# Five instruction streams of a decoder layer on eight cores, written out in another order

## The chip, the cores and the metric

The kernel runs on the 8 cores of one Trainium2 chip. Every core runs the same program on its own share of the output. The metric is the device time in microseconds (us) of the slowest core.

## What is computed

The reference is one decoder layer on `x` of 4 sequences, 512 tokens, 256 channels, in float32. It has three parts with a residual and a layer norm after each:

```python
# part 1: token shift, three projections, a linear recurrence over the 512 tokens
xk = x * mix_k + xx * (1.0 - mix_k)        # xx: x shifted by a token in half of the channels; xv, xr alike
k, v, r = xk @ Wk.T, xv @ Wv.T, xr @ Wr.T
out = (a + exp(u + k) * v) / (b + exp(u + k));  a = a*ew + exp(k)*v;  b = b*ew + exp(k)
x = layernorm(x + (sigmoid(r) * out) @ Wo.T)
# part 2: a second recurrence with the keys x and the values ctx, without weights
out = A + exp(u + x) * (ctx * Bm + max(t - 1, 0));  A = ed*A + exp(x)*ctx;  Bm = eg*Bm + exp(-x)
x = layernorm(x + out)
# part 3: sigmoid router, the best 2 of 8 experts, a mean weight per expert over groups of 512 tokens, a shared expert
x = layernorm(x + sum_e where(chosen_e, mlp_e(x) * mean_weight_e, 0) + mlp_shared(x))
```

The mean weights of the third part need the router's choice for all 2048 tokens.

## The kernel before

Every core does parts 1 and 2 for all four sequences (called `b`, 0 to 3) and the router's sums, and the feed-forward part only for its own 256 tokens, which lie in the sequence that the host puts first. Channels stand on the 128 partitions, in two halves `j`; the 512 tokens lie along a row. So nearly every step is an instruction on a 128 x 512 tile for one pair (b, j), eight times in all.

There is no scheduler. Each engine has a list of calls written out by hand, and the engine runs them in that order; a call first waits on semaphores for its inputs, and everything behind it on that engine waits with it. The order of the calls is thus the only thing that sets the order of the work.

Part 1 of a pair runs through the engines in this way:

- DVE (VectorE) `mix(b, m)` (L1020) makes the inputs of the projections k, v, r (m = 0, 1, 2) from `apart` (the shifted tokens less the tokens), which POOL (GpSimd) makes in `x_apart` (L294). For b = 3 ACT (ScalarE, `scale_apart`, L486) and POOL (`mix`, L300) do it.
- PE (TensorE) `project(b, m, j)` (L759, L761) goes through three PSUM banks in turn, so a projection waits until the one three places earlier has been read.
- ACT `exp_k`, `exp_r` (L471, L478) read two of them, DVE `weighted` (L1050) the third.
- DVE `weight_scan`, `denominator`, `quotient` (L1032, L1061, L1075), then `value_scan`, `numerator`, `gate_value` (L1032, L1067, L1084). All of these work in one PSUM bank, `scan_bank`: a scan waits for the last reader of that bank.
- Between them the reciprocal: ACT `log`, `inverse` (L492, L498), POOL `check` (L306), ACT `miss` (L504), POOL `refine` (L312); `gate_value` waits for `refined`.
- PE `out_project` (L793), then the norm: ACT `mean`, `variance` (L515, L525), POOL `scale_and_shift` (L318, L320), ACT `normalise` (L535), PE `turn` (L803).

Part 2: ACT `exp_x1`, `exp_minus_x1`, `copy_x1`; DVE `growing_scan`, `decaying_scan`, `cross_sum` (L1132); POOL `cross_in`, `cross_value`, `cross_timed`, `cross_boost`, `cross_residual` (L327 to L354), of which DVE does those of (1, 1), (2, 1) and (3, 1) itself (L1107 to L1124). `own_turn` on PE (L844) and `own_norm` on DVE (L1145) then make the tokens of part 3.

Part 3: PE `unit(u)` (L875) and `unit_down(u)` (L890) for u = 0 to 9, each `unit_down` waiting until ACT `keep_y` (L605) has read the one before; ACT `tanh`, `copy_gate`, `copy_up`; POOL `gate_up_product` (L359); DVE `hide` (L1172), which waits for the `unit_down` two places earlier (`y_ready`), since there are two `hidden` buffers. The router: ACT `square` (L564), PE `route` (L819), ACT `copy_sums`, PE `turn_sums`, DVE `keep_sums`, `router_moments`, `logits`, ACT `sigmoid`, DVE `rank` (L1219), `keep_best` (L1235), `shares`, `choose`, `own_choice`, PE `choice_sums`, DVE `mean_weights`, `combine` (L1280 to L1291). Round 0 of the router is sequences 0 to 2, round 1 is sequence 3.

## Time and profile before

| | |
|---|---|
| median of 3 runs | 140.47 us (130.73, 140.47, 140.49) |
| profiled execution | 130.86 us |
| its span on the slowest core (core 1) | 129.0 us |
| spans of all cores | 127.7 to 129.0 us |
| granted TensorE clock, mean of a core | 0.990 to 1.000 |

The profiled execution is one of the two near 130.8 us. The two of 140.5 us belong to a second, slower way in which a program on all eight cores sometimes runs. The profile is that of core 1: busy time of each engine, what an engine waited for, and when each instruction began. The time from one start to the next on an engine says what an instruction costs there: instructions overlap a little, so the next may begin before the time that the row gives has run out.

### The profile page before, as it was taken

What the parts mean: (1) busy time and instruction counts of PE and PEld (TensorE: products, weight loads), DVE (VectorE), ACT (ScalarE), POOL (GpSimd) and SP (SyncE); (2) the same over time, 40 slices, a digit from 0 to 9 for tenths busy, and PEclk for the clock granted to TensorE, in tenths of its full rate; (3) what the DMA queues carried; (4) which work ended last, traced back from release to release, by engine and by line L of the source; (5) the groups of instructions that cost most, each with busy time, mean ns of one, the idle gap of its engine ahead of it and who ended that gap; (6) DMA issues with size and microseconds to landing.
All of it is one profiled execution on the core that took longest, in us unless ns stands there. A gap on an engine that the chain in (4) does not pass through costs nothing.

```text
span 129.0 us, 1945 instructions; the slowest of 8 cores (127.7 to 129.0 us)
## 1 busy us (share of the span) xinstructions
PE 113.9 (88%) x572; PEld 76.7 (59%) x572; DVE 111.4 (86%) x240; ACT 85.8 (66%) x222; POOL 80.2 (62%) x80
## 2 busy tenths in 40 slices
PE   6989999689989899969998699799978897989950
PEld 6944443464444664428456488688747685768830
DVE  0638989995899996999999999999998999999891
ACT  3103075649999569399899879986689993543800
POOL 7303338701998999997489959679984967030021
PEclk9999999999999999999999999999999999999999
DMA  4799999995000000500000031000000000000002
GB/s 97 140 318 315 348 302 361 340 336 213 10 0 0 0 0 0 163 0 0 0 3 5 0 110 52 0 0 8 0 3 0 0 0 5 0 0 0 3 0 81
DMA packets 3306, 10.36 MB, mean 80 GB/s; under 512 B 480, under 2 KB 992, under 8 KB 2912
## 3 DMA queue, kind: packets, MB, share of 16 engines
q1 hardware_dynamic: 2864, 9.96, 24.2%
q10 hardware_dynamic: 432, 0.28, 0.8%
q8 instruction: 4, 0.07, 0.2%
q14 instruction: 6, 0.05, 0.1%
HBM read 9.98 MB, written 0.26 MB: 79 GB/s over the span
## 4 chain that ended last, share of the span: by engine, by line
DVE 53%; issue 14%; POOL 9%; ACT 8%; PE 8%; DMA 5%; POOLq 1%; DVEq 0%; ACTq 0%
DVE bank L1032 16%; DMA wk<-w_kvr 5%; DVE bank L1067 3%; DVE ekv L1084 3%; DVE xek L1132 3%; DVE er L1075 3%; DVE bank L1061 2%; DVE xsb L1032 2%; POOL xenk L340 2%; PE bank L761 2%; DVE mixed L1020 2%; DVE ekv L1050 2%; DVE hidden L1172 2%; POOL xek L347 2%; DVE xekv L1107 2%
## 5 line engine op out<-in xcount | busy, mean ns | idle before, releaser
L761 PE MATMUL bank<-mixed,wk 128*128 128x512 f32 x48 | 24.7, 596 | 0.4 <-DVE mixed L1020 0.2
L759 PE MATMUL bank<-x,wk 128*128 128x512 f32 x48 | 24.6, 595 | 0.4 <-DMA wk<-w_kvr 0.4
L875 PE MATMUL bank<-x_turned,gu 128*128 128x256 f32 x80 | 18.9, 383 | 1.1 <-DVE ekv L1050 1.1
L793 PE MATMUL bank<-wo,ekv 128*128 128x256 f32 x64 | 15.3, 385 | 2.4 <-DVE ekv L1084 2.4
L875 PEld LDWEIGHTS bank<-x_turned,gu 128*128 128x128 f32 x80 | 14.6, 190 | 3.8 <-issue 1.9
L761 PEld LDWEIGHTS bank<-mixed,wk 128*128 128x128 f32 x48 | 9.0, 190 | 12.6 <-issue 10.3
L793 PEld LDWEIGHTS bank<-wo,ekv 128*128 128x128 f32 x64 | 11.6, 190 | 5.7 <-issue 2.7
L1032 DVE TENSOR_TENSOR_SCAN bank<-bank,ek 128x512 f32<-128x512 f32 x8 | 9.8, 1231 | 4.8 <-ACT ek L471 4.4
L759 PEld LDWEIGHTS bank<-x,wk 128*128 128x128 f32 x48 | 8.6, 190 | 8.4 <-issue 7.4
L890 PE MATMUL bank<-dn,hidden 128*128 128x256 f32 x40 | 10.8, 396 | 1.5 <-ACT inv L605 0.7
L306 POOL TENSOR_TENSOR er<-er,inv 128x512 f32<-128x512 f32 x8 | 10.2, 1271 | 2.8 <-ACT inv L498 2.8
L471 ACT ACTIVATE ek<-bank 128x512 f32<-128x512 f32 x8 | 4.8, 594 | 9.2 <-PE bank L761 9.1
L312 POOL TENSOR_TENSOR inv<-inv,er 128x512 f32<-128x512 f32 x8 | 10.2, 1275 | 0.7 <-ACT er L504 0.7
L1032 DVE TENSOR_TENSOR_SCAN bank<-bank,ekv 128x512 f32<-128x512 f32 x8 | 9.8, 1230 | 0.7
L1032 DVE TENSOR_TENSOR_SCAN bank<-bank,xekv 128x510 f32<-128x510 f32 x8 | 9.8, 1227 | 0.7
L515 ACT ACTIVATE x<-bank 128x256 f32<-128x256 f32 x16 | 6.0, 380 | 5.6 <-PE bank L793 5.5
L294 POOL TENSOR_TENSOR apart<-x 128x512 f32<-128x512 f32 x3 | 3.8, 1265 | 9.1 <-DMA x<-x_turned 9.1
L890 PEld LDWEIGHTS bank<-dn,hidden 128*128 128x128 f32 x40 | 7.0, 189 | 3.9 <-ACT inv L605 1.6
L318 POOL TENSOR_TENSOR rstd<-veps,halves 128x4 f32<-128x4 f32 x4 | 4.1, 1026 | 8.3 <-ACT veps L528 8.3
L535 ACT ACTIVATE x<-bank,shift,rstd 128x256 f32<-128x256 f32 x16 | 7.8, 578 | 2.0 <-POOL shift L320 2.0
L1020 DVE SCALAR_TENSOR_TENSOR mixed<-apart,rest,x 128x512 f32<-128x512 f32 x9 | 7.9, 908 | 0.1
L334 POOL TENSOR_TENSOR xenk<-xsb,ctx 128x512 f32<-128x512 f32 x5 | 6.3, 1268 | 2.6 <-DVE xsb L1032 2.6
(152 smaller groups left out, 272.0 us busy)
## 6 DMA issues: line engine op xcount, KB each, us to landing
gu<-gate_up SPq DMA_DIRECT2D x1, 2560.0 KB, 20.4
ctx<-ctx_turned SPq DMA_DIRECT2D x4, 512.0 KB, 7.1
x<-x_turned SPq DMA_DIRECT2D x3, 512.0 KB, 10.4
x<-x_turned SPq DMA_DIRECT2D x5, 256.0 KB, 8.8
dn<-down SPq DMA_DIRECT2D x1, 1280.0 KB, 22.8
wk<-w_kvr SPq DMA_DIRECT2D x2, 256.0 KB, 7.3
wk<-w_kvr ACTq DMA_DIRECT2D x2, 128.0 KB, 6.8
wo<-w_o SPq DMA_DIRECT2D x1, 256.0 KB, 9.3
```

Of the source, the lines that this page charges most:

```text
L306: pool.tensor_tensor(er[:, p, j, :], er[:, p, j, :], inv[:, p, j, :], ALU.mult).then_inc(check_done, 1)
L312: pool.tensor_tensor(inv[:, p, j, :], inv[:, p, j, :], er[:, p, j, :], ALU.mult).then_inc(refined, 1)
L334: pool.tensor_tensor(xenk[:, p, j, :], xsb[:, p, j, :], ctx[:, p, j, :], ALU.mult).then_inc(pool_vb, 1)
L515: A.activation(x1[:, p, n, :], norm_tile(wo_banks[n // 2], n), ACT.Identity, accum_out=row_sum[:, p, n:n + 1]).then_inc(row_sums_done, 1)
L535: A.activation(x1[:, p, n, :], norm_tile(wo_banks[n // 2], n), ACT.Identity, bias=shift[:, p, n:n + 1], scale=rstd[:, p, n:n + 1]).then_in ...
L759: pe.matmul(bank[:, :], wk[:, m, j, 1, :], x_in(b, 2), start=True, stop=False)
L761: pe.matmul(bank[:, :], wk[:, m, j, 0, :], mixed[:, b % PARITY, m, :], start=False, stop=True)\
L793: last = pe.matmul(norm_tile(wo_banks[n // 2], n), ekv[:, b % PARITY, k, n * P:(n + 1) * P], wo[:, k, :], start=False, stop=k == JT - 1, s ...
L875: last = pe.matmul(kvr_banks[u % 2][:, g * OWN:(g + 1) * OWN], gu[:, k, u, g, :], x2_turned[:, k, :], start=g == 0 and k == 0, stop=k == J ...
L890: last = pe.matmul(kvr_banks[2][:, t * C:(t + 1) * C], hidden[:, u % 2, t * P:(t + 1) * P], dn[:, u, :], start=t == 0 and u != 1, stop=u ! ...
L1020: V.scalar_tensor_tensor(mixed[:, p, m, :], apart[:, p, :], rest[:, m:m + 1], x_in(b, 0), ALU.mult, ALU.add).then_inc(mixed_done, 1)
L1032: return V.tensor_tensor_scan(dst, decay[:, j:j + 1].broadcast_to([P, dst.shape[-1]]), src, 0.0, ALU.mult, ALU.add)
```

## The change

Every engine has the same instructions on the same buffers as before, and the DMA queue of SyncE is the same. The lists of calls stand in another order on PE, DVE, ACT and POOL. The parts of the diff that the text below speaks of:

```diff
@@ POOL
             x_apart(1)
-            x_apart(2)
             check(0, 0)
             refine(0, 0)
             check(0, 1)
+            refine(0, 1)
+            x_apart(2)
             x_apart(3)
-            refine(0, 1)
             scale_and_shift(0)
             check(1, 0)
-            mix(3, 0)
-            mix(3, 2)
             refine(1, 0)
@@ ACT
             exp_k(0, 0)
             exp_r(0, 0)
-            exp_k(0, 1)
             log(0, 0)
             inverse(0, 0)
+            exp_k(0, 1)
+            miss(0, 0)
...
+            tanh(8)
+            copy_sums(3)
             A.preload_act_table_set(SIGMOID_TANH)
@@ PE
             project(0, 0, 0)
             project(0, 2, 0)
-            residual(0)
             project(0, 1, 0)
             project(0, 0, 1)
             project(0, 2, 1)
+            residual(0)
@@ DVE
             mix(0, 0)
             mix(0, 2)
+            mix(0, 1)
             weight_scan(0, 0)
-            mix(0, 1)
+            denominator(0, 0)
+            quotient(0, 0)
             mix(1, 0)
             mix(1, 2)
-            denominator(0, 0)
             weighted(0, 0)
-            quotient(0, 0)
             weight_scan(0, 1)
...
             decaying_scan(0, 0)
             cross_sum(0, 0)
-            weight_scan(2, 1)
-            denominator(2, 1)
             weighted(2, 1)
-            quotient(2, 1)
+            weight_scan(3, 0)
+            denominator(3, 0)
+            quotient(3, 0)
+            center_gate()
+            weighted(3, 0)
             decaying_scan(0, 1)
             cross_sum(0, 1)
```

Three places, as instructions. The first is DVE at the start of sequence 0, behind the preparation of `apart`. `bank5` is `scan_bank`, `bank6` holds the decays, `bank2` is a projection. Before:

```order
L1020 SCALAR_TENSOR_TENSOR mixed<-apart,rest,x 128x512 x2
L1032 SCALAR_TENSOR_TENSOR bank5<-bank6,ek 128x512
L1020 SCALAR_TENSOR_TENSOR mixed<-apart,rest,x 128x512 x3
L1061 SCALAR_TENSOR_TENSOR bank5<-ek,eu,bank5 128x512
L1050 TENSOR_TENSOR ekv<-bank2,ek 128x512
L1075 SCALAR_TENSOR_TENSOR er<-er,bank5 128x512
L1032 SCALAR_TENSOR_TENSOR bank5<-bank6,ek 128x512
```

Now:

```order
L1020 SCALAR_TENSOR_TENSOR mixed<-apart,rest,x 128x512 x3
L1032 SCALAR_TENSOR_TENSOR bank5<-bank6,ek 128x512
L1061 SCALAR_TENSOR_TENSOR bank5<-ek,eu,bank5 128x512
L1075 SCALAR_TENSOR_TENSOR er<-er,bank5 128x512
L1020 SCALAR_TENSOR_TENSOR mixed<-apart,rest,x 128x512 x2
L1050 TENSOR_TENSOR ekv<-bank2,ek 128x512
L1032 SCALAR_TENSOR_TENSOR bank5<-bank6,ek 128x512
```

The third mix of sequence 0 has moved ahead of the first scan, and the first quotient ahead of the mixes of sequence 1. The second place is POOL in the middle of the program, behind the norm of sequence 0 (the rows L318, L320). Before:

```order
L306 TENSOR_TENSOR er<-er,inv 128x512
L300 TENSOR_TENSOR mixed<-mixed,x 128x512 x2
L312 TENSOR_TENSOR inv<-inv,er 128x512
L306 TENSOR_TENSOR er<-er,inv 128x512
L334 TENSOR_TENSOR xenk<-xsb,ctx 128x512
L312 TENSOR_TENSOR inv<-inv,er 128x512
L327 TENSOR_TENSOR xekv<-xek,ctx 128x512
L334 TENSOR_TENSOR xenk<-xsb,ctx 128x512
L340 TENSOR_TENSOR xenk<-xenk,tm 128x512
L347 TENSOR_TENSOR xek<-xek,xenk 128x512
```

Now:

```order
L306 TENSOR_TENSOR er<-er,inv 128x512
L312 TENSOR_TENSOR inv<-inv,er 128x512
L306 TENSOR_TENSOR er<-er,inv 128x512
L334 TENSOR_TENSOR xenk<-xsb,ctx 128x512
L340 TENSOR_TENSOR xenk<-xenk,tm 128x512
L334 TENSOR_TENSOR xenk<-xsb,ctx 128x512
L312 TENSOR_TENSOR inv<-inv,er 128x512
L300 TENSOR_TENSOR mixed<-mixed,x 128x512
L340 TENSOR_TENSOR xenk<-xenk,tm 128x512
L327 TENSOR_TENSOR xekv<-xek,ctx 128x512
L347 TENSOR_TENSOR xek<-xek,xenk 128x512
```

The mixes of sequence 3 (L300) have moved from ahead of the second `check` to behind the cross work of sequence 0. The third place is DVE near the end, behind the last `cross_sum`; `bank7` holds the router's sums, `bank0` and `bank1` the last units. Before:

```order
L1140 TENSOR_TENSOR xek<-x1_turned,xek 128x512
L1219 MAX ranked<-padded 128x8 x12
L1158 SCALAR_TENSOR_TENSOR gated<-gated,bank0 128x256
L1235 MATCH_REPLACE kept<-ranked,padded 128x10 x12
L1183 COPY r_sums<-bank7 128x40
L1226 SCALAR_TENSOR_TENSOR weight_sum<-ranked 128x12
L1229 RECIPROCAL weight_sum<-weight_sum 128x12
L1190 SCALAR_TENSOR_TENSOR r_sq<-r_sums 128x4
```

Now:

```order
L1158 SCALAR_TENSOR_TENSOR gated<-gated,bank0 128x256
L1172 SCALAR_TENSOR_TENSOR hidden<-gated,bank0 128x256
L1183 COPY r_sums<-bank7 128x40
L1200 TENSOR_TENSOR padded<-r_sums,r_rstd 128x12x8
L1204 TENSOR_TENSOR padded<-padded,consts 128x12x8
L1190 SCALAR_TENSOR_TENSOR r_sq<-r_sums 128x4
L1192 TENSOR_SCALAR r_var<-r_sums 128x4
L1194 TENSOR_TENSOR r_var<-r_var,r_sq 128x4
L1219 MAX ranked<-padded 128x8 x12
```

`hide(8)` (L1172) and the sums of the last sequence (L1183) have moved ahead of the logits and of the ranking of round 0, which stood in front of them.

## Rows read from the trace of the kernel before

**Rows 1.** The page, part 1: busy time of each engine, share, instructions.

```profile
PE 113.9 (88%) x572; PEld 76.7 (59%) x572; DVE 111.4 (86%) x240; ACT 85.8 (66%) x222; POOL 80.2 (62%) x80
```

**Rows 2.** Waits: engine, line, releaser, total, times, longest (us).

```profile
DVE xek L1132 <- POOL xek L354: 1.0, 1, 1.0
DVE ekv L1050 <- PE bank L761: 0.7, 1, 0.7
DVE xsb L1032 <- ACT xenk L552: 0.4, 1, 0.4
```

**Rows 3.** Timeline of DVE, opening: start, us, line, operation, idle before.

```profile
6.01 1.41 DVE L1020 SCALAR_TENSOR_TENSOR mixed<-apart,rest,x 128x512 f32<-128x512 f32 x2
10.20 1.23 DVE L1032 TENSOR_TENSOR_SCAN bank<-bank,ek 128x512 f32<-128x512 f32 x1 [2.77 <-ACT ek L471]
11.34 3.04 DVE L1020 SCALAR_TENSOR_TENSOR mixed<-apart,rest,x 128x512 f32<-128x512 f32 x3
14.30 0.74 DVE L1061 SCALAR_TENSOR_TENSOR bank<-ek,eu,bank 128x512 f32<-128x512 f32 x1
...
16.62 1.23 DVE L1032 TENSOR_TENSOR_SCAN bank<-bank,ek 128x512 f32<-128x512 f32 x1 [0.39 <-ACT ek L471]
17.89 0.75 DVE L1061 SCALAR_TENSOR_TENSOR bank<-ek,eu,bank 128x512 f32<-128x512 f32 x1
18.68 0.69 DVE L1075 SCALAR_TENSOR_TENSOR er<-er,bank 128x512 f32<-128x512 f32 x1
...
26.71 1.23 DVE L1032 TENSOR_TENSOR_SCAN bank<-bank,ek 128x512 f32<-128x512 f32 x1
...
32.60 1.23 DVE L1032 TENSOR_TENSOR_SCAN bank<-bank,ek 128x512 f32<-128x512 f32 x1 [1.25 <-ACT ek L471]
33.74 1.25 DVE L1020 SCALAR_TENSOR_TENSOR mixed<-apart,rest,x 128x512 f32<-128x512 f32 x1
34.92 0.74 DVE L1061 SCALAR_TENSOR_TENSOR bank<-ek,eu,bank 128x512 f32<-128x512 f32 x1
```

**Rows 4.** Timeline of PE, projections of sequence 0.

```profile
11.01 1.04 PE L784 MATMUL bank<-ident,x 128*128 128x128 f32 x8
11.89 1.02 PE L759 MATMUL bank<-x,wk 128*128 128x512 f32 x2
13.11 1.12 PE L761 MATMUL bank<-mixed,wk 128*128 128x512 f32 x2 [0.20 <-DVE mixed L1020]
```

**Rows 5.** Timeline of POOL, middle: first and last steps of its long stretch.

```profile
31.64 1.04 POOL L318 TENSOR_TENSOR rstd<-veps,halves 128x4 f32<-128x4 f32 x1 [6.80 <-ACT veps L528]
...
54.20 1.26 POOL L354 TENSOR_TENSOR xek<-xek,x_turned 128x512 f32<-128x512 f32 x1
55.42 1.27 POOL L306 TENSOR_TENSOR er<-er,inv 128x512 f32<-128x512 f32 x1
```

**Rows 6.** Timeline of DVE, late: cross work, hides and the tail.

```profile
73.51 1.62 DVE L1107 TENSOR_TENSOR xekv<-xek,ctx 128x512 f32<-128x512 f32 x1
...
108.54 0.73 DVE L1132 SCALAR_TENSOR_TENSOR xek<-bank,xeu_inv,xek 128x510 f32<-128x510 f32 x1
...
110.12 0.25 DVE L1200 TENSOR_TENSOR padded<-r_sums,r_rstd 128x96 f32<-128x96 f32 x1
...
120.37 0.48 DVE L1287 SCALAR_TENSOR_TENSOR total<-inv,factor,total 128x256 f32<-128x256 f32 x1 [0.30 <-DVE factor L1270]
```

**Rows 7.** Timeline of PE, tail: unit_down(6), unit(9), route(3).

```profile
109.04 1.13 PE L890 MATMUL bank<-dn,hidden 128*128 128x256 f32 x4 [0.69 <-ACT inv L605]
110.00 1.89 PE L875 MATMUL bank<-x_turned,gu 128*128 128x256 f32 x8
112.08 0.64 PE L819 MATMUL bank<-xek,router 128*32 128x128 f32 x16 [0.18 <-ACT xenk L564]
```

**Rows 8.** Timeline of ACT: the table load ahead of the sigmoids.

```profile
104.54 1.28 ACT L723 ACT_TABLE_LOAD   x1
105.87 0.38 ACT L591 ACTIVATE gated<-bank 128x256 f32<-128x256 f32 x1
```

More of the change, by code:

```diff
@@ L687, in _ @@
             exp_x1(2, 1)
-            copy_x1(2, 0)
-            copy_x1(2, 1)
+            tanh(2)
             copy_gate(2)
             copy_up(2)
+            square(1, 0)
+            copy_sums(0)
             copy_gate(3)
-            square(1, 0)
-            tanh(2)
             tanh(3)
-            copy_sums(0)
             copy_up(3)
@@ L700, in _ @@
             variance(3)
+            tanh(4)
             copy_gate(4)
             copy_up(4)
-            tanh(4)
-            copy_sums(1)
             normalise(3)
-            copy_gate(5)
-            copy_up(5)
             exp_minus_x1(3, 0)
@@ L946, in _ @@
             project(2, 1, 0)
+            project(2, 0, 1)
+            project(2, 2, 1)
             residual(1)
@@ L1003, in _ @@
             stay_warm(1)
+            unit_down(9)
             choice_sums(0)
-            unit_down(9)
             choice_sums(1)
@@ L1355, in _ @@
             quotient(0, 1)
-            mix(1, 1)
-            weighted(0, 1)
             value_scan(0, 0)
             numerator(0, 0)
+            weighted(0, 1)
             gate_value(0, 0)
@@ L1363, in _ @@
             gate_value(0, 1)
+            mix(1, 1)
+            weight_scan(1, 0)
             mix(2, 0)
-            weight_scan(1, 0)
+            mix(2, 2)
+            mix(2, 1)
+            weighted(1, 0)
             denominator(1, 0)
-            mix(2, 2)
-            weighted(1, 0)
             quotient(1, 0)
             weight_scan(1, 1)
-            mix(2, 1)
             denominator(1, 1)
@@ L1379, in _ @@
             gate_value(1, 0)
+            weight_scan(2, 0)
+            denominator(2, 0)
+            quotient(2, 0)
             value_scan(1, 1)
@@ L1382, in _ @@
             gate_value(1, 1)
-            weight_scan(2, 0)
-            denominator(2, 0)
             weighted(2, 0)
-            quotient(2, 0)
+            weight_scan(2, 1)
+            denominator(2, 1)
+            quotient(2, 1)
             decaying_scan(0, 0)
             cross_sum(0, 0)
-            weight_scan(2, 1)
-            denominator(2, 1)
             weighted(2, 1)
-            quotient(2, 1)
+            weight_scan(3, 0)
[3 more added lines that the diff above has]
+            weighted(3, 0)
             decaying_scan(0, 1)
@@ L1396, in _ @@
             numerator(2, 0)
-            growing_scan(1, 0)
+            own_norm()
             gate_value(2, 0)
-            weight_scan(3, 0)
-            own_norm()
-            weighted(3, 0)
-            denominator(3, 0)
-            quotient(3, 0)
             weight_scan(3, 1)
@@ L1409, in _ @@
             gate_value(2, 1)
-            center_gate()
-            growing_scan(1, 1)
-            cross_value(1, 1)
+            growing_scan(1, 0)
+            value_scan(3, 0)
             weighted(3, 1)
-            cross_in(1, 1)
-            cross_timed(1, 1)
-            cross_boost(1, 1)
-            decaying_scan(1, 0)
-            cross_sum(1, 0)
-            value_scan(3, 0)
             numerator(3, 0)
@@ L1422, in _ @@
             value_scan(3, 1)
-            hide(0)
-            hide(1)
-            growing_scan(2, 0)
+            cross_in(1, 1)
             numerator(3, 1)
             gate_value(3, 1)
+            growing_scan(1, 1)
+            cross_value(1, 1)
+            cross_timed(1, 1)
+            cross_boost(1, 1)
+            hide(0)
+            decaying_scan(1, 0)
+            growing_scan(2, 0)
+            hide(1)
+            cross_sum(1, 0)
             decaying_scan(1, 1)
@@ L1446, in _ @@
             cross_value(3, 1)
-            keep_sums(1)
             cross_in(3, 1)
             cross_timed(3, 1)
+            keep_sums(1)
             cross_boost(3, 1)
             decaying_scan(3, 0)
+            cross_sum(3, 0)
+            hide(5)
+            decaying_scan(3, 1)
+            cross_residual(3, 0)
+            cross_sum(3, 1)
             keep_sums(2)
-            hide(5)
-            cross_sum(3, 0)
+            cross_residual(3, 1)
             router_moments(0)
             hide(6)
-            decaying_scan(3, 1)
             gate_hidden(7)
-            cross_sum(3, 1)
             hide(7)
-            cross_residual(3, 0)
+            gate_hidden(8)
+            hide(8)
+            keep_sums(3)
             logits(0)
-            cross_residual(3, 1)
+            router_moments(1)
             rank(0)
-            gate_hidden(8)
-            keep_best(0)
-            keep_sums(3)
-            shares(0)
-            router_moments(1)
-            choose(0)
-            hide(8)
             gate_hidden(9)
             logits(1)
+            keep_best(0)
+            rank(1)
+            shares(0)
+            shares(1)
+            keep_best(1)
             hide(9)
-            rank(1)
-            keep_best(1)
-            shares(1)
+            choose(0)
             choose(1)
```

178 lines of the change are left out of this document (90 added, 88 removed).

## The prediction, made before the changed kernel ran

> **What bounds the kernel now.** I read the page first for the busy times. DVE is busy for 111.4 us of a span of 129.0, PE for 113.9, ACT and POOL for 85.8 and 80.2 [rows 1]. A busy PE is not a full PE, so the waits decide, and I read them for DVE next. From its first scan at 10.20 us to the weighted sum of the experts at 120.37 DVE has five waits of note: 0.39 and 1.25 for `ek` [rows 3], 0.7 for a projection, 1.0 for POOL, 0.4 for ACT [rows 2]. That is 3.8 us in 110. DVE's queue is the bound, and its own order decides. The end can come earlier in three ways only: less waiting, work moved into the 2.77 us before the first scan [rows 3], or instructions that run faster because nothing disturbs them.
>
> The last is real. I read DVE's timeline for instructions that cost more than their like. Two mixes from 6.01 take 0.70 each; the three from 11.34, with POOL at work on `apart`, cost 14.30 - 11.34 = 2.96, so 0.99 each; the one at 33.74 costs 1.18 [rows 3]; `cross_in(1, 1)` takes 1.62 [rows 6]. All have both inputs in SBUF. The steps that read PSUM stay at 0.75 and 0.69 [rows 3].
>
> **Prices.** Start to start on DVE: a scan with its own `denominator` behind it 17.89 - 16.62 = 1.27, `denominator` then `quotient` 0.79; a scan with something unrelated behind it 11.34 - 10.20 = 1.14, which is 0.13 less [rows 3]. I counted the neighbours that depend on each other in the two lists: 53 before, 55 now. Two times 0.13 is a loss of 0.3. For a 128x512 step with unrelated work behind I take 0.65, an estimate: the middle of the 0.61 to 0.70 that these rows give for steps like it. A projection of four matmuls costs twice 0.86, since the one held at 13.11 is the second half of that started at 11.89; transposing the residual costs 0.88 [rows 4]. A POOL step on 128x512 costs 55.42 - 54.20 = 1.22 to 1.27 [rows 5].
>
> **The opening.** `mix(0, 1)` now runs in the idle 2.77 us and costs nothing; its cover is the wait for the first `ek`, and 0.7 is what it would cost without. The scan starts at 10.20 as before. Then denominator 11.47, quotient 12.26, two mixes 12.93 to 14.3 (POOL's `x_apart(1)` has ended by then and `check(0, 0)` has not begun, so 0.67 each), `weighted` 14.27 to 14.95. PE no longer stops: `project(0, 1, 0)` at 11.01 in the place of the residual, then `project(0, 0, 1)` 12.73 to 14.45, so the second `ek` is there at 15.2 where the scan before began at 16.62 [rows 3, 4]. DVE waits 0.3 for it and goes on: 15.26, 16.53, 17.32, `value_scan` 18.1, ..., `mix(1, 1)` 24.06, `weight_scan(1, 0)` 24.75. The same work was done at 26.71 [rows 3]. **Lead 1.96.**
>
> **Sequence 1.** Mixes of sequence 2 follow; `x_apart(3)` waits for `mix(1, 1)` and so meets the first of them, 0.25. `quotient(1, 0)` ends at 30.2. On ACT `exp_k(1, 1)` stands behind `log(1, 0)`, which needs that quotient, so it begins at 30.7 and DVE waits about 1.1 for it, as it waited 1.25 before [rows 3]. What was a disturbed mix of 1.18 behind that scan stands ahead of it. `denominator(1, 1)` comes at 32.6 against 34.92 [rows 3]. **Lead 2.3.**
>
> **The middle, and POOL.** POOL worked without a stop from 31.64, ending `cross_residual(0, 1)` at 55.46 [rows 5]. Now the two mixes of sequence 3 have left the place near 34 us, where POOL therefore stands idle, and its long stretch starts with `check(1, 1)` at about 36.4: fifteen steps of 1.25 and the norm of 1.25, 20.0 us, end at 56.4, one later than before though DVE is earlier. DVE asks for the result in `cross_sum(0, 1)` at 56.6: the order of DVE has put `weight_scan(3, 0)` to `weighted(3, 0)` in front. So the wait of 1.0 for POOL before [rows 2] is gone, for a new one of 0.25 for `ek` of (3, 0), and the margin is 0.2. `own_turn` and the norm follow 2.3 earlier, `gate_value(2, 1)` ends at 66.9. **Lead 3.0** for the same set of work.
>
> **The late stretch.** DVE goes through 36.6 us from there to `cross_sum(3, 1)` at 103.9 without a wait that I can find; `cross_in(1, 1)` is taken disturbed, at 1.0 for 0.65. The last `cross_sum` before began at 108.54 [rows 6]; the keeping of sums, `router_moments(0)`, `hide(6)` and `gate_hidden(7)`, 1.2 us, now stand behind it and one `cross_residual` of 0.6 ahead of it. 108.54 - 103.9 - 1.2 + 0.6 gives **lead 4.0**; the 1.0 since 66.9 is the 0.4 wait for ACT [rows 2] and the less disturbed hides.
>
> **The tail.** Here part of it goes again. `hide(8)` waits for `unit_down(6)`, which PE now has behind `route(3)`. The last `cross_residual` is done at 105.4, its square at 106.05, `route(3)` at 107.2, `unit_down(6)` (0.96 [rows 7]) at 108.2. DVE reaches `hide(8)` at 107.2 and waits 1.1, and the logits of round 0, which waited for nothing of this, stand behind it: 108.75. Before they stood at 110.12 and the experts' sum began 10.25 later [rows 6]; of that a `cross_residual`, a `gate_hidden` and a `hide`, 1.25, are no longer in between. 108.75 + 9.0 is 117.75, and 0.15 for `gate_hidden(9)`, which waits for `tanh(9)` at 110.6. So 117.9 against 120.37 [rows 6]: **2.5 us** are left. Behind that nothing changes.
>
> The table load of ACT used to be covered by other work at 104.54. It now stands behind `copy_sums(3)`, 107.6 to 108.9 by its 1.28 us, and `tanh` began 0.05 after it [rows 8]; `sigmoid(0)` is asked for at 109.2, a cover of 0.3. The Trainium skill (ScalarE: Activation LUTs, What ACT_TABLE_LOAD costs) puts a switch at 1.28 us and a drain of 1.38 behind it. By that `sigmoid(0)` would come at 110.3 and the sum would be 1 us more; this trace shows the load but no drain, so the sum goes by the row.
>
> What I could not price from a row is how often DVE steps with two SBUF inputs meet POOL now. The two meetings that I found, 0.25 and 0.35, are in the sum. Bounds for all of them: 0 and, for three `cross_in` at up to 0.94 (1.62 less 0.68 [rows 6, 3]), 2.8. I take 0.9, so 0.3 more than is in the sum, nearer the lower, as five of the six mixes of sequences 1 and 2 now run while POOL waits. The Trainium skill (GPSIMD Engine Reference, Specifications) says that GpSimd shares its SBUF interfaces with VectorE, with contention for instructions of two SBUF inputs. The trace agrees, with 1.62 for such a step [rows 6]; by it every such step may meet POOL, which is the upper bound, and the sum would be 1.9 more.
>
> **Sum.** 129.0 - 2.5 + 0.3 is a span of 126.8. What lay around the span, 130.86 - 129.0, stays: 128.7 us. The forecast is for executions like the profiled one, not for the median of 140.47, which is that of the slower way.
>
> **Rivals.** (a) The tail does not take its 1.5 back, because the router's chain comes early enough that `hide(8)` finds its buffer free, or because round 1, which is ready sooner, makes it up: the lead of 4.0 less 0.3, so 127.2. For it: PE is far ahead of its old time. Against: the order of PE. 0.17. (b) POOL gives the lead back in the middle. Its stretch is continuous and the margin is 0.2, so each 1 us that it starts or runs later is 1 us at `cross_sum(0, 1)` and at `own_turn`. At 2 us the time is 128.7 + 2.0 = 130.7. Against: its last steps before were as dense and cost 1.22 to 1.27 each [rows 5]. 0.17. (c) Slower: the tail has become one chain, `route(3)`, `unit_down(6)`, `hide(8)`, then 9.6 us of DVE to the experts' sum. If `route(3)` came where it was, at 112.08 [rows 7], the chain would end at 112.08 + 1.2 + 1.0 + 9.6 = 123.9, 3.5 us later than before: 130.86 + 3.5 = 134.4. `route(3)` begins at 106.1 in my sum; from 108.6 on all of the gain is gone, and it takes 111.2 to be 2% slower. 0.08.
>
> **How the numbers follow.** The forecast has 0.58, with its own range 127.8 to 130.6 from the bounds of the disturbed steps (0.9 less, 1.9 more). A measurement of this kernel can tell about 2% from no change; 2% below 130.86 is 128.2. Of the forecast's 0.58 some 0.21 lie below that. Faster: 0.21 + 0.17 = 0.38; within 2%: 0.37 + 0.17 = 0.54; slower 0.08. The range for 8 in 10 takes in (a), with 0.2 to spare, and (b): 127.0 to 130.7.
>
> **What would show it.** `weight_scan(1, 0)` near 24.8; a wait of about 1.1 for `ek` near 31; no wait of DVE for `cross_sum(0, 1)` near 56.6, though POOL ends `cross_residual(0, 1)` only just before; `out_project(3)` near 81 to 85; the last 128x510 `cross_sum` near 104; a wait of about 1 for `unit_down(6)` in front of `hide(8)`; the experts' sum near 117.9. I am wrong if a wait for POOL of over 1 us stands near 57, if the second `ek` is not there by 15.5, or if DVE's busy time has grown.

## The result and the profile after

The changed kernel takes 132.95 us (median of 5 runs, 132.84 to 141.91) where the kernel before has 131.13 (130.73 to 140.49). Their ratio is 1.0172, with an interval of [1.0142, 1.0202]: slower by 1.7%, and whether it is 2% stays open. The time is 4.25 us over the prediction and outside its range. Ratios and times below leave out executions in the slower way that the section on the profile before describes, so some kernels have only a few times and no ratio.

The head of the page of after, with the spans and mean granted clocks of the cores behind it:

```profile
span 131.2 us, 1945 instructions; the slowest of 8 cores (127.6 to 131.2 us)
PE 114.8 (88%) x572; PEld 78.7 (60%) x572; DVE 112.1 (85%) x240; ACT 86.5 (66%) x222; POOL 80.2 (61%) x80
PEclk9999999999999999999999999999998559999999
```

```profile
core 0: 131.2 us, clock 0.974
...
core 4: 127.6 us, clock 0.981
...
core 6: 130.8 us, clock 0.968
```

DVE's busy time has grown by 0.7 against [rows 1], with the same instructions; the prediction had named that as a sign of being wrong. The granted clock of TensorE falls to half of its full speed for two slices near the end. The cores, 1.3 us apart before, now lie 3.6 us apart. The slowest is core 0. DVE on it, at the places of [rows 3, 6]:

```profile
9.69 1.23 DVE L1032 TENSOR_TENSOR_SCAN bank<-bank,ek 128x512 f32<-128x512 f32 x1 [1.21 <-ACT ek L471]
...
24.45 1.22 DVE L1032 TENSOR_TENSOR_SCAN bank<-bank,ek 128x512 f32<-128x512 f32 x1
...
31.07 1.23 DVE L1032 TENSOR_TENSOR_SCAN bank<-bank,ek 128x512 f32<-128x512 f32 x1 [1.18 <-ACT ek L471]
32.33 0.76 DVE L1061 SCALAR_TENSOR_TENSOR bank<-ek,eu,bank 128x512 f32<-128x512 f32 x1
...
57.03 0.75 DVE L1132 SCALAR_TENSOR_TENSOR xek<-bank,xeu_inv,xek 128x510 f32<-128x510 f32 x1 [0.87 <-POOL xek L354]
...
87.42 1.76 DVE L1107 TENSOR_TENSOR xekv<-xek,ctx 128x512 f32<-128x512 f32 x1
...
94.55 1.83 DVE L1172 SCALAR_TENSOR_TENSOR hidden<-gated,pair 128x256 f32<-128x256 f32 x2
...
99.34 1.47 DVE L1107 TENSOR_TENSOR xekv<-xek,ctx 128x512 f32<-128x512 f32 x1
...
101.33 0.18 DVE L1183 COPY r_sums<-bank 128x40 f32<-128x40 f32 x1
...
106.22 0.73 DVE L1132 SCALAR_TENSOR_TENSOR xek<-bank,xeu_inv,xek 128x510 f32<-128x510 f32 x1
108.46 0.20 DVE L1183 COPY r_sums<-bank 128x40 f32<-128x40 f32 x1 [1.51 <-PE bank L826]
...
111.47 0.42 DVE L1158 SCALAR_TENSOR_TENSOR gated<-gated,bank 128x256 f32<-128x256 f32 x1 [0.61 <-ACT gated L591]
113.12 0.42 DVE L1172 SCALAR_TENSOR_TENSOR hidden<-gated,bank 128x256 f32<-128x256 f32 x1 [1.24 <-PE bank L890]
...
122.50 0.48 DVE L1287 SCALAR_TENSOR_TENSOR total<-inv,factor,total 128x256 f32<-128x256 f32 x1 [0.30 <-DVE factor L1270]
```

The opening is there: `weight_scan(1, 0)` 14.76 us behind the first scan, where it was 26.71 - 10.20 = 16.51 [rows 3]. Two things are new. Three rows of DVE with both inputs in SBUF take 1.5 to 1.8 us (the one at 94.55 holds two hides). Behind the last `cross_sum`, at 106.22, DVE waits three times: 1.51 and 1.24 for TensorE, and 0.61 for ACT, which waited for TensorE itself. POOL on the same core, beside the first two of those steps:

```profile
87.25 1.39 POOL L354 TENSOR_TENSOR xek<-xek,x_turned 128x512 f32<-128x512 f32 x1
...
94.74 1.36 POOL L327 TENSOR_TENSOR xekv<-xek,ctx 128x512 f32<-128x512 f32 x1 [1.80 <-ACT xek L545]
```

POOL's step runs from 87.25 to 88.64, and DVE's, which began at 87.42, ends at 89.18, 0.54 behind it. That is as if DVE stood still until POOL is nearly through and then did its work. TensorE on the same core, and its clock in stretches of 2 us (columns: busy time and count of PE, of its weight loads, of DVE, ACT and POOL, then the granted clock):

```profile
87.67 1.03 PE L890 MATMUL bank<-dn,hidden 128*128 128x256 f32 x4
90.66 1.13 PE L890 MATMUL bank<-dn,hidden 128*128 128x256 f32 x4 [1.97 <-DVE total L1177]
...
101.57 1.08 PE L819 MATMUL bank<-xek,router 128*32 128x128 f32 x16 [3.31 <-DVE r_sums L1183]
...
103.43 2.08 PE L890 MATMUL bank<-dn,hidden 128*128 128x256 f32 x4
105.30 3.01 PE L875 MATMUL bank<-x_turned,gu 128*128 128x256 f32 x8
...
110.94 0.64 PE L819 MATMUL bank<-xek,router 128*32 128x128 f32 x16
```

```profile
100.00:102.00 2.00, 0.43 (x9) 0.40 (x13) 2.00 (x5) 0.00 (x0) 1.92 (x3) 0.69 0.00 0
102.00:104.00 2.00, 2.00 (x31) 1.49 (x22) 1.86 (x3) 0.00 (x0) 0.62 (x1) 0.50 0.00 0
104.00:106.00 2.00, 2.00 (x6) 1.62 (x5) 2.00 (x4) 0.45 (x1) 0.00 (x0) 0.50 0.00 0
106.00:108.00 2.00, 2.00 (x7) 1.59 (x7) 0.95 (x2) 0.86 (x4) 0.73 (x1) 0.61 0.00 0
```

TensorE stands idle for 1.97 us ahead of `unit_down(2)`, and for 3.31 ahead of `route(2)`, which waits until `keep_sums(1)` on DVE has read the sums of the sequence before. That step stands behind `cross_timed(3, 1)` in DVE's new list and ahead of `cross_in(3, 1)` in the old one. During the second idle time the clock falls from 2.4 GHz to 1.2 (granted 0.50), and the work behind it is slow: `unit(7)` takes 3.01 for 1.89 [rows 7]. `route(3)` begins at 110.94, and my sum had it at 106.1.

Not all cores show this. Cores 1 and 5 do; on cores 2, 3 and 4 the clock falls after the first idle time already; on cores 6 and 7 it keeps 1.00 behind both and goes to 0.81 near 109 us. Core 4, the fastest:

```profile
90.00:92.00 2.00, 0.89 (x4) 0.68 (x4) 2.00 (x3) 1.31 (x4) 1.92 (x4) 1.00 0.01 4
92.00:94.00 2.00, 2.00 (x34) 1.39 (x32) 1.86 (x3) 0.75 (x2) 1.38 (x3) 0.50 0.00 0
```

So there were two theories for the missing 4.25 us, and they need not exclude each other. (T1) TensorE's idle time lets its clock fall, and the slow matmuls hold up the tail. (T2) DVE's steps meet POOL's more often than I took. The rival to both was my rival (c) in its plain form: the new order of the tail is one long chain, whatever the clock does.

### The profile page after: what moved, and what is told of

Read it like the earlier page. It is cut to its first block, busy times and chain, and to the rows that moved or that the text cites. A ratio compares the mean times of both kernels' runs of the same rounds, so it can differ in the third digit from the quotient of the medians.

```text
span 131.2 us, 1945 instructions; the slowest of 8 cores (127.6 to 131.2 us)
## 1 busy us (share of the span) xinstructions
PE 114.8 (88%) x572; PEld 78.7 (60%) x572; DVE 112.1 (85%) x240; ACT 86.5 (66%) x222; POOL 80.2 (61%) x80
## 4 chain that ended last, share of the span: by engine, by line
DVE 49%; PE 16%; POOL 14%; issue 11%; DMA 4%; ACT 2%; POOLq 1%; DVEq 0%
DVE bank L1032 14%; DMA wk<-w_kvr 4%; PE bank L875 3%; DVE ekv L1084 3%; PE bank L890 3%; PE bank L759 3%; POOL mixed L300 3%; DVE bank L1067 3%; PE bank L761 3%; DVE hidden L1172 3%; DVE xekv L1107 3%; DVE bank L1061 2%; DVE xsb L1032 2%; DVE xek L1132 2%; PE bank L819 2%
## 5 line engine op out<-in xcount | busy, mean ns | idle before, releaser
L875 PE MATMUL bank<-x_turned,gu 128*128 128x256 f32 x80 | 19.9, 399 | 1.0 <-DVE ekv L1050 1.0
L875 PEld LDWEIGHTS bank<-x_turned,gu 128*128 128x128 f32 x80 | 15.8, 202 | 3.9 <-issue 1.6
L890 PE MATMUL bank<-dn,hidden 128*128 128x256 f32 x40 | 11.8, 421 | 2.8 <-DVE total L1177 2.0
L354 POOL TENSOR_TENSOR xek<-xek,x_turned 128x512 f32<-128x512 f32 x6 | 7.8, 1307 | 0.9 <-DVE xek L1124 0.6
L438 POOL TENSOR_TENSOR f_rstd<-f_veps,halves 128x1 f32<-128x1 f32 x2 | 1.2, 605 | 11.7 <-DVE f_veps L1304 11.7
```

Source lines behind the costliest of these rows:

```text
L354: pool.tensor_tensor(xek[:, p, j, :], xek[:, p, j, :], x1_turned[:, p, j, :], ALU.add).then_inc(pool_s, 1)
L875: last = pe.matmul(kvr_banks[u % 2][:, g * OWN:(g + 1) * OWN], gu[:, k, u, g, :], x2_turned[:, k, :], start=g == 0 and k == 0, stop=k == J ...
L890: last = pe.matmul(kvr_banks[2][:, t * C:(t + 1) * C], hidden[:, u % 2, t * P:(t + 1) * P], dn[:, u, :], start=t == 0 and u != 1, stop=u ! ...
```

## The experiments

**e1: keep TensorE busy in the idle time.** The matmuls of `unit_down(3)` are done four times over.

```diff
-                for t in range(OT):
+                for t in [t for _ in range(4 if u == 3 else 1) for t in range(OT)]:
                     last = pe.matmul(kvr_banks[2]
```

> The changed kernel with the two matmul pairs of unit_down(3) computed four times over instead of once (the result is the same), so that TensorE works for about 3 us of the 3.3 us in which it stood idle ahead of route(2). Theory 1 (the clock): TensorE's granted clock falls to 0.5 after that idle stretch, route(2), unit_down(4) and unit(7) take longer, and DVE waits 1.5 us for the turned sums and later again for hide(8). With the stretch filled the clock stays at 1.0 between 100 and 108 us on the cores where it fell there, the wait of 1.5 us ahead of keep_sums(2) is gone, and the kernel is 1.5 to 2.5 us faster than the changed one (130.5 to 131.5 us), though it computes more. Theory 2 (DVE and POOL meeting) and theory 3 (the serial tail) expect no gain: 133 us or, with 3 us more of PE work, more.

Measured: 131.04 and 131.46 us, ratio to before 1.0029 [0.9995, 1.0063]. These are two of eleven executions; the other nine, at 133.9 to 138.1 us, are left out. TensorE on the slowest core, core 3:

```profile
97.75 3.62 PE L890 MATMUL bank<-dn,hidden 128*128 128x256 f32 x16
102.11 0.64 PE L819 MATMUL bank<-xek,router 128*32 128x128 f32 x16 [0.74 <-DVE r_sums L1183]
...
103.12 1.13 PE L890 MATMUL bank<-dn,hidden 128*128 128x256 f32 x4
104.08 1.89 PE L875 MATMUL bank<-x_turned,gu 128*128 128x256 f32 x8
```

`route(2)` begins no earlier than in after, measured from `cross_in(1, 1)`: 28.6 us behind it in both. Only the work in front of it is more. On all eight cores the clock stays at 1.00 from 98 to 122 us, the matmuls take their old times, and 1.4% of the kernel's time is gone. T1 holds. From the last `cross_sum` to the experts' sum it is 13.8 us here, and 16.3 on core 0 of after.

The fall to 0.50 is not all of it. Cores 6 and 7 of after, which went to 0.81 instead, took 57.4 us from `cross_in(1, 1)` to their end, core 0 took 58.2, and the cores of e1 took 55.7 to 56.2. Cores 6 and 7 ended at 130.8 and 131.1 us, about as late as core 0. So the 1.4% is the price of the slow clock at either level. No run here shows what brings the 0.81, nor that e1 keeps it away: in its nine other executions two or more cores had a mean clock of 0.941 or less.

**e2: the one line.** `keep_sums(1)` goes back ahead of `cross_in(3, 1)`, the rest is the kernel after.

```diff
@@ DVE
             cross_value(3, 1)
+            keep_sums(1)
             cross_in(3, 1)
             cross_timed(3, 1)
-            keep_sums(1)
```

> The changed kernel with keep_sums(1) on DVE back where it was, ahead of cross_in(3, 1) instead of behind cross_timed(3, 1). Nothing else moves. route(2) on TensorE waits for it and for nothing later, so its idle stretch shrinks from 3.3 us to about 0.7. Theory 1 (the clock) expects granted clock 1.0 behind it and 1.5 to 2.5 us less than the changed kernel (130.5 to 131.5 us). Theory 2 and 3 expect at most the 0.3 us or less by which route(2) itself was late for anything: 132.5 to 133 us.

Measured: 1.0061 [1.0036, 1.0086], TensorE's idle time on the slowest core 1.32:

```profile
100.34 0.64 PE L819 MATMUL bank<-xek,router 128*32 128x128 f32 x16 [1.32 <-DVE r_sums L1183]
```

Most of the loss hung on the place of one step of 0.2 us. DVE reaches the last `cross_sum` at the same time as in after (33.2 us behind `cross_in(1, 1)`), so the line cost nothing on DVE itself. The idle time ahead of `unit_down(2)`, 1.98, is still there, and on four of the eight cores the clock falls behind it; these four end at 127.7 to 128.2 us, ahead of the other four.

**e3: the old tail.** The new order up to `hide(7)`, and the tails of DVE, ACT and PE as before.

```diff
@@ DVE
             hide(7)
+            logits(0)
+            rank(0)
             gate_hidden(8)
-            hide(8)
+            keep_best(0)
             keep_sums(3)
-            logits(0)
+            shares(0)
             router_moments(1)
-            rank(0)
+            choose(0)
+            hide(8)
...
@@ PE
-            route(3)
             unit_down(6)
+            route(3)
```

> The changed kernel with the old tail: unit_down(6) ahead of route(3) on TensorE, hide(8) and keep_sums(3) behind the ranking of round 0 on DVE, and the table load ahead of tanh(7) on ACT. Theory 3 (the tail has become one chain behind route(3)) expects the waits of 1.24 us and 0.6 us ahead of hide(8) and gate_hidden(8) to go and 1.5 to 2 us less than the changed kernel: 131 to 131.5 us. Theories 1 and 2 put the loss ahead of the tail, so that keep_sums(2) still waits 1.5 us, and expect at most 0.8 us less: 132.2 us or more.

Measured: 1.0127 [1.0069, 1.0186], an interval that holds the 1.0172 of after. TensorE was idle for 3.32 ahead of `route(2)` again on the slowest core. The order of the tail by itself is not what made the kernel slow; that it adds up to 1% is not ruled out.

**e4 and e12: the new front alone.** New lists up to `gate_value(2, 1)`, the order of before behind it.

> The new order up to gate_value(2, 1) on DVE, out_project(2, 1) on TensorE, the first table load on ACT and check(3, 1) on POOL, and the old order from there on (cross_in(1, 0) to refine(3, 1) on POOL stand as now). This tells whether the lead of 3.0 us that the new order has at about 67 us is real and lives through the old second half. If it does, the kernel is 2.5 to 3 us faster than before: 128 to 128.5 us. If the old second half eats it by waits of its own (for gate_up_product or cross_in on POOL, whose times were tuned to the old front), 129.5 to 131 us. If the loss of the changed kernel comes from its front, it is as slow as that: 133 us.

> The kernel of e4_new_front once more, for an interval, beside e9: the changed front half, the order of before behind it. In its one look it had 130.1 and 130.9 us where the kernel before had 131.0. Theory (the front half's lead is real, 0.7 of it reaches the end, TensorE is never idle long): 0.992 to 0.997 of before. Rival (within the spread of the cores' starts): 0.999 to 1.003.

Measured: 130.12 and 130.91 (e4) and 130.17 (e12), where before had medians of 131.0; too few for a ratio. Every core has a granted clock of 0.99 or more from 84 to 122 us. On DVE of the slowest core a new wait and a meeting stand in the old second half:

```profile
81.28 1.40 DVE L1172 SCALAR_TENSOR_TENSOR hidden<-gated,pair 128x256 f32<-128x256 f32 x1 [0.69 <-POOL pair L359]
```

The last `cross_sum` begins 0.7 earlier than before on this core (107.81 against 108.54 [rows 6]), so of the lead at `gate_value(2, 1)`, some 2 us (3.0 in the prediction), 0.7 reaches the end. The lead in front is real; an order that doesn't expect it spends it.

**e5: take three meetings away.** The kernel of e2, with three POOL steps on 64 columns for 512: `cross_residual(2, 0)`, `cross_in(3, 0)` and `cross_timed(3, 0)`. Their other columns are not computed. Lines are 3 or 4 lower in this kernel and in e10, e11 and e13.

```diff
-                pool.tensor_tensor(xekv[:, p, j, :], xek[:, p, j, :], ctx[:, p, j, :], ALU.mult).then_inc(pool_xekv, 1)
+                n = 64 if (b, j) == (3, 0) else T
+                pool.tensor_tensor(xekv[:, p, j, 0:n], xek[:, p, j, 0:n], ctx[:, p, j, 0:n], ALU.mult).then_inc(pool_xekv, 1)
```

> The kernel after with keep_sums(1) put back ahead of cross_in(3,1), and with three of GpSimd's steps cut from 512 columns to 64: the residual of (2,0) and the first product and the addition of (3,0). They are the steps that VectorE's cross_in(2,1), hides (3) and (4) and cross_in(3,1) stood beside. The outputs of those columns are not computed. Theory (VectorE's steps that read and write only SBUF stand still while GpSimd's steps run, and this took 1.1, 1.1 and 0.8 us more than the steps cost alone): cross_in(2,1) takes 0.7, the two hides 0.75 together, cross_in(3,1) 0.7; cross_sum(3,1) begins 2.5 to 3.0 earlier than with the one line moved alone (104.0 to 104.5 on its slowest core, which had 107.0); the time falls from 131.5 to between 129.0 and 129.8 us, near the 128.7 that was predicted. Rival (the three places only hid waits that come anyway: for ScalarE's copies, for TensorE's sums): the steps get short, waits for ACT or PE of 2 us or more stand in their place, and the time stays between 130.8 and 131.5.

Measured: 129.77 and 129.69 us; ratio 0.986 [0.966, 1.005], too wide to use. DVE on the slowest core, core 1:

```profile
88.28 0.81 DVE L1110 TENSOR_TENSOR xekv<-xek,ctx 128x512 f32<-128x512 f32 x1
94.45 0.75 DVE L1175 SCALAR_TENSOR_TENSOR hidden<-gated,pair 128x256 f32<-128x256 f32 x2
98.27 1.79 DVE L1110 TENSOR_TENSOR xekv<-xek,ctx 128x512 f32<-128x512 f32 x1
```

Two of the three meetings are gone as expected. The third came back: POOL, ahead by two short steps, had reached `cross_boost(3, 0)`, and `cross_in(3, 1)` stood still for that. A meeting can't be priced away one at a time. The last `cross_sum` came 1.6 earlier than in e2, measured from `cross_in(1, 1)`, for 2.5 to 3.0 expected.

**e10: take the fourth away too.** As e5, with `cross_boost(3, 0)` on 64 columns.

> As e5_short_pool (keep_sums(1) back in its old place, three GpSimd steps on 64 columns), with GpSimd's cross_boost(3,0) on 64 columns too; those columns of its output are not computed. In e5 cross_in(3,1) of VectorE only met this next step and took 1.79 us. Theory (the meetings are all that was mis-sized in the middle): cross_in(3,1) takes 0.7, cross_sum(3,1) begins 30.5 us behind the start of cross_in(1,1) (33.2 in the kernel after, 31.6 in e5), and the time is 128.5 to 128.9, the predicted 128.7. Rival (a wait for ACT or PE stands there then): 129.3 to 129.7 as in e5.

Measured: 128.27, 128.82 and 129.00 us, ratio 0.9837 [0.9803, 0.9872]. DVE on the slowest core, core 7:

```profile
87.66 0.81 DVE L1111 TENSOR_TENSOR xekv<-xek,ctx 128x512 f32<-128x512 f32 x1
...
93.84 0.75 DVE L1176 SCALAR_TENSOR_TENSOR hidden<-gated,pair 128x256 f32<-128x256 f32 x2
97.65 0.82 DVE L1111 TENSOR_TENSOR xekv<-xek,ctx 128x512 f32<-128x512 f32 x1
...
103.96 0.73 DVE L1136 SCALAR_TENSOR_TENSOR xek<-bank,xeu_inv,xek 128x510 f32<-128x510 f32 x1
...
108.40 0.42 DVE L1176 SCALAR_TENSOR_TENSOR hidden<-gated,bank 128x256 f32<-128x256 f32 x1 [1.06 <-PE bank L894]
...
117.79 0.48 DVE L1291 SCALAR_TENSOR_TENSOR total<-inv,factor,total 128x256 f32<-128x256 f32 x1 [0.32 <-DVE factor L1274]
```

These are the times that I had predicted: the last `cross_sum` at 103.96 (103.9), a wait of 1.06 for `unit_down(6)` (1.1), the experts' sum at 117.79 (117.9). T2 holds. For the first of them there is luck in it: DVE comes out of the middle 0.9 late here, and the stretch behind it, with no meeting left, is 36.3 for the 37.0 of the prediction. The four short steps also relieve POOL itself, so the 2.2% against e2 is an upper bound for the meetings.

**e11: the same with the line in its changed place.**

> The kernel after as it is (keep_sums(1) behind cross_timed(3,1)) with the four GpSimd steps on 64 columns, whose other columns are not computed. Against e10 it differs in the one line alone. Theory (without the meetings TensorE's idle time ahead of route(2) is about 2.2 instead of 3.3, and that ahead of unit_down(2) 1.0 instead of 2.0; the clock falls on some cores behind the former only): 128.7 to 130.2, some cores 1.2 to 2 us longer than the others with granted clock 0.5 for some 4 us behind route(2), no core with 0.5 behind unit_down(2). Rival (the drop needs more than 3 us of idle time): no core below 0.99, and the time equal to e10 within 0.2%.

Measured: 128.49 twice, ratio 0.9822 [0.9792, 0.9851]. The fall of the clock that I expected did not come. TensorE was idle for 0.95 ahead of `route(2)`, for 2.2 expected and 3.31 in after, and for 1.0 ahead of `unit_down(2)`, for 1.97. So the meetings did a second thing: they held up steps of DVE for which TensorE waited. On cores 2 to 7 of the profiled execution the clock is 1.00 from 86 to 120 us (cores 0 and 1 ran at 0.81 all that time). (POOL also has four steps less to do here, so 3.5% between this and after is an upper bound for the meetings and the clock together.) The rival's time came, but its reason, that the fall needs over 3 us of idle time, is wrong, as core 4 above shows after 2.0.

**e13: the idle time without the meetings.** As e11, with `keep_sums(1)` behind `decaying_scan(3, 0)`.

> As e11_four_short_late (the four GpSimd steps on 64 columns, the other columns not computed), with keep_sums(1) of VectorE moved two steps further, behind cross_boost(3,1) and decaying_scan(3,0). VectorE's work is the same and meets nobody; TensorE's idle time ahead of route(2) grows from 0.95 to 3.0 us. Theory (the idle time by itself lets the clock fall): on several of the eight cores, as in the kernel after, the granted clock is 0.5 for 3 to 5 us behind route(2); cores that show it end 1.2 to 2.4 us later than e11's, and the time is 129.7 to 131.0. Rival (the fall has another cause, such as what GpSimd and VectorE do meanwhile, and idle time is harmless): all cores at 0.99 or more; the time is 128.5 to 129.0, since only route(2) and unit_down(4) come 2 us later.

Measured: 130.81, the only time left. In the profiled execution cores 2 to 5 ran at 0.81 from 86 us on and are not read; TensorE and its clock on core 0, one of the other four:

```profile
100.60 0.65 PE L823 MATMUL bank<-xek,router 128*32 128x128 f32 x16 [3.02 <-DVE r_sums L1187]
...
103.16 3.00 PE L879 MATMUL bank<-x_turned,gu 128*128 128x256 f32 x8
```

```profile
100.00:102.00 2.00, 1.40 (x34) 1.17 (x35) 2.00 (x5) 0.00 (x0) 0.00 (x0) 1.00 0.00 0
102.00:104.00 2.00, 2.00 (x6) 1.55 (x5) 1.95 (x3) 0.60 (x2) 0.00 (x0) 0.50 0.00 0
```

DVE meets nobody and reaches the last `cross_sum` as in e11 (30.4 us behind `cross_in(1, 1)` in both). The clock falls all the same on cores 0, 1, 6 and 7, and from `cross_in(1, 1)` to the end they take 3.1 to 3.3 us more than cores 2 to 7 of e11. So the idle time is enough for the fall. Most of the 3.3 is not the clock's: `route(2)` and what follows it on TensorE come 2.05 later. In the run of 130.81 the cores with a mean clock of 0.996 and 0.997 have spans 127.3 to 128.8, those at 0.982 to 0.987 128.4 to 129.0, and e11 had 125.1 to 126.7.

**e7: the one line in the kernel before.**

```diff
@@ DVE, kernel before
             cross_value(3, 1)
-            keep_sums(1)
             cross_in(3, 1)
             cross_timed(3, 1)
+            keep_sums(1)
```

> The kernel before with one line moved: keep_sums(1) from ahead of cross_in(3,1) to behind cross_timed(3,1), as the change has it. Theory (TensorE's idle time ahead of route(2) by itself lets the clock fall): the wait of route(2) for the sums grows from 0.5 to between 2.0 and 2.7 us, the granted clock falls to about 0.5 for some us behind it, route(2) and unit_down(4) take up to 1.7 times as long, and the time rises by 0.5 to 1.5% (131.7 to 133.0). Rival (the clock needs both idle stretches of the kernel after, of which the kernel before has no equal to the first, with 0.25 and 0.9 us there): the wait grows to 2.0 to 2.7 but the clock stays at 0.99 and the time within 0.3% of before.

Measured: 1.0101 [1.0044, 1.0158]. The idle time ahead of `route(2)` is 1.69. On seven cores the clock stays, and they end 0.9 later from `cross_in(1, 1)` on. On core 5 it falls, and that core is 1.6 longer still, which is the kernel's time. Of the six executions behind the ratio, three have a core with a mean clock of 0.982 or 0.983 and take 132.8 to 133.4 us; the three without take 131.6 to 132.1. Core 5:

```profile
103.00 0.93 PE L819 MATMUL bank<-xek,router 128*32 128x128 f32 x16 [1.69 <-DVE r_sums L1183]
...
104.71 2.06 PE L890 MATMUL bank<-dn,hidden 128*128 128x256 f32 x4
```

The rival is refuted, since one idle stretch is enough. The theory had the wait too long, 2.0 to 2.7 for 1.69, and some 0.9 us of the loss came without the clock.

**e6 and e8: other orders behind e2.** In e8 `hide(8)` stands behind `router_moments(1)`; e6 has that and three moves against the meetings.

```diff
@@ DVE (e8)
-            hide(8)
             keep_sums(3)
             logits(0)
             router_moments(1)
+            hide(8)
```

> All of the computation. The kernel after with keep_sums(1) put back, and hide(8) moved behind router_moments(1), three steps (1.1 us) later. Theory (behind cross_sum(3,1) the end is set by VectorE's own list, so its wait of 1.06 us for the bank that unit_down(6) writes is lost time): the wait falls to 0.1 or less, rank(0) begins 1.0 earlier, and the time falls from 131.5 to 130.6 (0.7%). Rival (the end hangs on unit_down(8) and (9), whose hidden vectors come later by this move): unit_down(8) starts 1 us later, the experts' sum waits for it, and the time is 131.5 to 132.0.

> All of the computation. The kernel after with keep_sums(1) put back, and five steps of VectorE moved: shared_and_residual ahead of cross_boost(2,1), so that unit_down(2) on TensorE may start 0.7 earlier; hide(3) behind growing_scan(3,0); hide(4) directly ahead of cross_in(3,1), so that the steps that stand still for GpSimd stand together and wait once; hide(8) behind router_moments(1), so that its wait of 1.1 for unit_down(6) is filled with logits(0). Theory: one of three meetings (about 1.0) and most of the wait of 1.1 go; 131.5 falls to between 129.8 and 130.6, level with or under the kernel before (131.1). Rival (GpSimd's steps follow one another without a gap from 97.7 to 102.6, so the hide that was moved only meets another one, and later hides make TensorE idle longer, its clock falling again): 131.5 or more, granted clock of the slowest core under 0.98.

Measured: e8 1.0092 [1.0021, 1.0164]; e6 131.48 and 131.65 us. The theory missed both times, and e6 came out at the rival's time. In e8 the wait of 1.06 went to another step on DVE, `keep_sums(3)`, and is 1.17 there (core 2, clock 1.00), since `turn_sums(3)` stands behind the same `unit_down(6)` on TensorE:

```profile
110.88 0.20 DVE L1183 COPY r_sums<-bank 128x40 f32<-128x40 f32 x1 [1.17 <-PE bank L826]
```

In e6 the moved hide met another POOL step, and TensorE was idle for 2.10 ahead of `unit_down(5)`, with the clock at 0.50 behind it on three cores, core 0, the slowest, among them.

**e9 and e14: the new front with the hide moved.** The kernel of e4, with the step that waited and met POOL moved.

```diff
@@ DVE (on e4)
             value_scan(3, 1)
             hide(0)
-            hide(1)
-            growing_scan(2, 0)
             numerator(3, 1)
             gate_value(3, 1)
+            growing_scan(2, 0)
+            hide(1)
```

> All of the computation. The changed front half up to gate_value(2,1) with the order of before behind it, as in e4_new_front, and hide(1) of VectorE's list moved from ahead of growing_scan(2,0) to behind it, with numerator(3,1) and gate_value(3,1) ahead of both. In e4 hides (0) and (1) waited 0.69 us for GpSimd's gate_up_product and then took 1.40 beside its residual, so 1.4 to 1.5 of the front's lead of about 2 us went there. Theory: both go, cross_sum(1,1) begins 1.4 earlier than in e4; at growing_scan(3,0) the wait for ScalarE's xenk grows from 0.44 to about 1.3, since normalise(3) moves only by about 0.6; the time is 129.5 to 130.0 us (e4: 130.1), 0.9% under before. Rival (the wait for xenk takes back all of it): 130.1 to 130.4.

> e9_front_hide once more, all of the computation, for an interval: its one comparable run was 128.9 where the kernel before had 130.6 to 131.1. Theory: 0.982 to 0.990 of the kernel before. Rival (that run was an early start of all cores by chance): 0.992 to 1.000.

Measured: 128.92 us (e9), for a kernel before of 130.6 to 131.1. It is the only time left of 12, none of them from e14, so there is no interval, and what e14 was to decide stays open. In the profiled executions of the two, the twelve cores with a mean clock of 0.99 or more span 125.7 to 127.1, and the cores of before 127.7 to 129.0: shorter by some 2 us where the clock is full. Wait and meeting are gone (`hide(1)`, core 5):

```profile
83.20 0.40 DVE L1172 SCALAR_TENSOR_TENSOR hidden<-gated,pair 128x256 f32<-128x256 f32 x1
```

The profile shows no wait for `xenk` on this core, where I expected one of 1.3 to take a part back, and the one time is 0.6 below the 129.5 to 130.0 expected.

## Why the prediction was wrong

The cores' first scans come at 8.5 to 10.3 us, so the times are taken from the first scan of the core: 10.20 on core 1 before, 9.69 on core 0 after.

| step | predicted | measured | off by |
|---|---|---|---|
| `weight_scan(1, 0)` | 14.6 | 14.8 | +0.2 |
| `denominator(1, 1)` | 22.4 | 22.6 | +0.2 |
| `cross_sum(0, 1)` | 46.4 | 47.3 | +0.9 |
| end of `gate_value(2, 1)` | 56.7 | 57.8 | +1.1 |
| last `cross_sum` | 93.7 | 96.5 | +2.8 |
| experts' sum | 107.7 | 112.8 | +5.1 |

The 5.1 is 0.2 from the opening, 0.9 from the middle, 1.7 from the late stretch and 2.3 from the tail. The time missed by only 4.25: core 0's first scan came 0.5 earlier than the one the sum started from, and the sum had 0.3 for meetings outside these steps.

**The opening and sequence 1** were right. The wait for `ek` was 1.18 for 1.1.

**The middle** missed by one wait. "The wait of 1.0 for POOL is gone" was wrong: it is 0.87. POOL's `cross_residual(0, 1)` ends at 56.9 on core 0, which is 1.0 later than the 56.4 of the prediction when both are taken from the first scan. POOL's stretch took 20.7 for the 20.0 of the sum, which had 1.25 for every step: a POOL step that needs the result of the one before it comes 1.35 to 1.41 behind it (46.59 to 47.94, 52.89 to 54.30, 54.30 to 55.66). The margin of 0.2 was too thin, as rival (b) said, and it cost 0.9 of its 2.

**The late stretch** has the first of the two errors. It was sized at 37.0 us and took 38.7. Without three of the meetings it is 35.9 (38.7 less the 33.2 - 30.4 = 2.8 between after and e11), and the prediction had 36.6 for it with one meeting of 0.35 on top, so its other steps were sized some 0.7 too long, which hid a part. The term "how often DVE steps meet POOL", taken at 0.9 with 2.8 as its upper bound, measured 2.8 in three places alone: about 1.0 for `cross_in(2, 1)`, 1.1 for two hides, 0.8 for `cross_in(3, 1)`, with 0.2 at the mixes of sequence 2 besides. I took the value near the lower bound because the mixes had come free of POOL. That was true of the mixes and said nothing about the late stretch, where POOL's list is dense. I also bounded only `cross_in` and left out the hides, which read two SBUF inputs too. The Trainium skill (GPSIMD Engine Reference, Specifications) names exactly that condition, and the sentence of the prediction that goes by it, 1.9 more, was the better value: with it the last `cross_sum` would have been sized within 1 us.

**The tail** has the second. "`route(3)` at 106.1" and "a wait of 1.1, then 108.75" are what e10 shows, once DVE meets nobody: 106.22, then 1.06 and the logits at 108.85, and 117.79 at the end. In after the stretch from the last `cross_sum` to the experts' sum took 16.3 for the 14.0 predicted, and e1 shows 13.8 with nothing changed but a busy TensorE. The step that failed is one that the prediction does not have: it follows DVE's list and looks at TensorE only where DVE waits for it. It does not name `keep_sums(1)` or the wait of `route(2)` for it, and it takes TensorE at full speed throughout. What stood there was an idle time of 3.31 us and a granted clock of 0.50 behind it. Rival (c) had the right end and the right chain, `route(3)` late, and its price fits: with `route(3)` at 110.94 it gives 110.94 + 1.2 + 1.0 + 9.6 = 122.7, where the experts' sum came at 122.50. It had 0.08, since I found no reason for `route(3)` to be late. The reason was the slow clock and not the order of the tail, so the rival was right in its chain and not in what would set it off.

**The two are one chain.** The meetings cost DVE 2.8 us, and they made TensorE wait: without them its idle times are 1.0 and 0.95 for 1.97 and 3.31 (e11), and its clock stays. With them, the place of `keep_sums(1)` decides (e2); without them it decides nothing (e10 and e11, 0.9837 and 0.9822). By e1 the slow clock was worth 1.4% of the time, some 1.9 us; by e11 against after, meetings and clock together at most 3.5%. The Trainium skill (TensorE: Matmul & The Clock Gate, What's actually happening) says that the throttled state is the default and that activity lifts it. The trace agrees: in e13 the clock is at 0.50 behind 3.02 us without a matmul, and in e1, where repeated matmuls fill most of the idle time ahead of `route(2)`, it stays at 1.00.

**The table load** was covered, as taken: on core 0 of after it ends at 113.67, and `sigmoid(0)`, at 114.15, waits 0.48 for DVE. Whether a drain follows the load can't be told from that.

## What to carry to other kernels

When a list is reordered, follow each moved step to everyone who waits for it, however short it is, and write down the idle time of TensorE as a result of its own: an idle time that the path does not see can still be paid in slow matmuls behind it. Steps of VectorE with two SBUF inputs should be priced against GpSimd's list at the time where they will run, at up to the length of GpSimd's step, and making one of the two shorter or moving it may only change which step it meets. A lead won early is kept only if the lists of the other engines behind it are laid out for it.
